# Layer-1 attention with V stationary and P streaming, the sums' reciprocals spread through memory

**Trace summary.** One profiled execution on the slowest core, in us unless ns is written; L12 is line 12 of the kernel. 1 busy time (PEld: TensorE's weight loads), 2 busy tenths in 40 slices (PEclk: granted clock), 3 DMA queues, 4 the chain that ended last, 5 costly groups with the idle time before them and its releaser, 6 DMA issues.

```text
span 1308.3 us, 19807 instructions
## 1 busy us (share of the span) xinstructions
PE 1187.3 (91%) x7254; PEld 1035.8 (79%) x7254; DVE 993.3 (76%) x1832; ACT 628.5 (48%) x1130; POOL 321.5 (25%) x284
## 2 busy tenths in 40 slices
PE   6699998677859996989689999999999999999998
PEld 6588886466648885677589999999999999999877
DVE  4667775578677886995578788887878878787885
ACT  4477775256411111543356555555555555555541
POOL 2566664576100000000312121120201212011132
PEclk9799999799879998899799999999999999999989
DMA  5000000443100002000301011010111101101001
GB/s 209 1 1 0 0 0 1 121 133 106 39 17 1 0 0 74 13 1 0 109 15 44 25 40 42 25 54 17 34 36 33 50 25 33 38 29 33 25 9 57
DMA packets 23472, 48.74 MB, mean 37 GB/s; under 512 B 2768, under 2 KB 5712, under 8 KB 23392
## 3 DMA queue, kind: packets, MB, share of 16 engines
q1 hardware_dynamic: 20800, 39.22, 9.5%
q0 software_dynamic: 2592, 8.46, 2.3%
HBM read 41.70 MB, written 5.96 MB: 36 GB/s over the span
## 4 chain that ended last, share of the span: by engine, by line
PE 48%; DVE 3%; ACT 1%; DMA 0%; issue 0%; SPq 0%; DVEq 0%
PE ps L31 15%; PE ps L32 15%; PE ps L33 15%; PE ps L1864 2%; PE ps L1800 1%; DMA raw_in<-in_Wqkv 0%; DVE E L2164 0%; DVE stats L2128 0%; DVE X L2075 0%; DVE T L2033 0%; DVE xh L2090 0%; DVE XTl L2095 0%; PE ps L1875 0%; DVE Pl L2174 0%; PE ps L1894 0%
## 5 line engine op out<-in xcount | busy, mean ns | idle before, releaser
L550 POOL TENSOR_TENSOR PTl<-PT,PTh 128x512 fp32r<-128x512 f32 x64 | 82.5, 1290 | 61.7 <-ACT PTh L478 61.7
L2049 DVE TENSOR_TENSOR QT1l<-T,QT1h 128x512 fp32r<-128x512 f32 x64 | 95.9, 1498 | 1.2 <-ACT QT1h L1950 1.2
L2019 ACT ACTIVATE ATh<-ps 128x512 fp32r<-128x512 f32 x64 | 38.4, 599 | 98.8 <-PE ps L1864 98.8
L1944 ACT ACTIVATE SW<-ps 64x512 f32<-64x512 f32 x128 | 75.9, 593 | 18.7 <-DVE T L2033 16.2
L1996 ACT ACTIVATE E<-ps 128x512 f32<-128x512 f32 x64 | 38.3, 598 | 94.1 <-PE ps L33 94.0
L1687 POOL TENSOR_TENSOR Wi0l<-stage,Wi0h 128x768 fp32r<-128x768 f32 (+1 forms) x18 | 31.2, 1736 | 205.3 <-ACT Wi0h L1682 205.3
L1687 POOL TENSOR_TENSOR Wi1l<-stage,Wi1h 128x768 fp32r<-128x768 f32 x16 | 29.7, 1855 | 200.3 <-ACT Wi1h L1682 200.3
L31 PE MATMUL ps<-XTh,Wi0h 128*128 128x256 f32 x256 | 75.9, 296 | 0.0
L1950 ACT ACTIVATE QT1h<-T 128x512 fp32r<-128x512 f32 x64 | 40.4, 631 | 72.5 <-DVE T L2044 72.5
L31 PE MATMUL ps<-XTh,Wi1h 128*128 128x256 f32 x256 | 75.1, 293 | 0.0
L32 PE MATMUL ps<-XTl,Wi0h 128*128 128x256 f32 x256 | 73.1, 286 | 0.0
(11 more groups left out here) (351 smaller groups left out, 4209.9 us busy)
## 6 DMA issues: line engine op xcount, KB each, us to landing
stage<-in_Wqkv SPq DMA_DIRECT2D x30, 384.0 KB, 3.2
stage<-in_Wo SPq DMA_DIRECT2D x28, 256.0 KB, 3.0
ctx_in<-in_ctx SPq DMA_DIRECT2D x8, 256.0 KB, 6.0
X<-in_x SPq DMA_DIRECT2D x1, 2048.0 KB, 11.4
w_down_quantized<-H SPq DMA_DIRECT2D x8, 256.0 KB, 2.1
wdT<-w_down_quantized SPq DMA_DIRECT2D x2, 1024.0 KB, 6.3
out_x<-X SPq DMA_DIRECT2D x8, 256.0 KB, 2.0
wq_in<-in_L_xattn_Wq SPq DMA_DIRECT2D x1, 1024.0 KB, 13.3
```

What stands on the lines that cost most here:

```text
L550: pool.tensor_tensor(by_group(PTs[1], g), by_head(PT[:, g % 2]), by_group(PTs[0], g).bitcast(F32), ALU.subtract).then_inc(pt_lo, 1)
L1944: act.activation(SW[to * HF:(to + 1) * HF], psQ(half)[(1 - to) * HF:(2 - to) * HF], ACT.Copy)\
L2019: act.activation(AT[0][:, u], psA.rearrange("p (j n) -> p j n", j=J1), ACT.Copy).then_inc(S["at_hi"], 1)
L2049: dve.tensor_tensor(QT[1][:, at], T[:], QT[0][:, at].bitcast(F32), ALU.subtract)\
```

**Starting point.**

| what | before |
|---|---|
| median of 3 runs | 1311.87 us (1310.13 to 1312.57) |
| profiled execution, its time and its span | 1310.09 us, 1308.3 us |
| PE busy | 1187.3 us (91%) |
| DVE busy | 993.3 us (76%) |
| ACT busy | 628.5 us (48%) |
| POOL busy | 321.5 us (25%) |
| granted TensorE clock, mean | 0.957 |

**Task.**

```python
q = apply_rope(q)                      # x @ Wq, 32 heads
k = apply_rope(k)                      # context @ Wk, 8 heads
logits = jnp.einsum('btkgd,bTkd->bkgtT', q, k).astype(jnp.float32)
logits = logits * ATTN_MULT
logits = MAX_ATTN_VAL * jnp.tanh(logits / MAX_ATTN_VAL)
logits = jnp.where(m, logits, -1e+30)
weights = jax.nn.softmax(logits, axis=-1)
attn = jnp.einsum('bkgtT,bTkd->btkgd', weights, v)
attn = attn.reshape(b, t, h * d)
return attn @ Wo
```

**Modification.** V becomes the stationary operand and P streams past it, 512 columns at a time. The weighed result then already has the head's columns on the partitions, and the transposes fall away. The softmax's sums are made by a stationary block of ones (8 columns) in two matmuls. They lie along the free axis, so their reciprocals must reach all partitions: ScalarE copies the sums out, a transfer spreads row 0 over 64 partitions, VectorE takes the reciprocals, a transfer stores them in memory, a third loads them to all 128 partitions, and VectorE multiplies. The output product runs two steps behind. The sums and the weighing stand last in TensorE's step. The sums take the bank of the scores. The splitting of weights moves to one slice a step, and GpSimd's part waits for the keys' high half. The tail's order changes accordingly.

```diff
 # TensorE
+                def weigh(s, u):
+                    if first_step(s):
+                        pe.wait_ge(S["preset"], 1)
+                    pe.wait_ge(S["p_lo"], s + 1)
+                    pe.matmul(psD, ones[:], Ph[:], start=True, stop=False)
+                    pe.matmul(psD, ones[:], Pl[:], start=False, stop=True).then_inc(S["sum_psum"], 1)
+                    need(pe, S["a_ready"], s - 1)
+                    mm3(pe, psO(s), V[0][:, u], V[1][:, u], Ph[:], Pl[:], True, True).then_inc(S["pv_psum"], 1)
 
                 def body(g, n, b, s, last_group):
                     u, pp = b % 2, b // 2 % 2
                     pe.wait_ge(S["q_lo"], s + 2 - u)
                     pe.wait_ge(S["k_lo"], s + 1)
+                    need(pe, S["sum_out"], s)
                     mm3(pe, psS, ...)
                     if follows(s, 1):
                         project_kv(n2, b2)
+                    if s >= 2:
+                        output(s - 2)
                     if follows(s, HALVES):
                         project_q(n3, pair, half, 0)
                         turn_k(s + 1)
                         project_q(n3, pair, half, 1).then_inc(S["q_psum"], 1)
-                    pe.wait_ge(S["p_lo"], s + 1)
-                    pe.wait_ge(S["at_lo"], s + 1)
-                    for j in range(J1):
-                        p = slice(j * P, (j + 1) * P)
-                        last = mm3(pe, psV[:, j // 2, j % 2], Ph[:, p], Pl[:, p], V[0][:, u], V[1][:, u], True, True)
-                    last.then_inc(S["pv_psum"], 1)
-                    if not first_step(s):
-                        output(n0, 1 - u, pp0, (0, 1))
-                    pe.wait_ge(S["a_ready"], s + 2)
-                    for j in range(J1):
-                        last = pe.transpose(psA[:, j * P:(j + 1) * P], A[:, j], ident[:])
-                    last.then_inc(S["at_psum"], 1)
-                        output(n0, 1 - u, pp0, (2, 3)).then_inc(S["y_psum"], 1)
+                    weigh(s, u)
 # ScalarE
                     if follows(s, 1):
                         v_high(s + 1, 1 - u)
+                    for group, w in plan(g, b):
+                        split_hi(act, group, group % 2, w)
+                    if follows(s, 1):
                         k_high(s + 1)
+                    sums_out(s)
                     if follows(s, 2):
                         q_high(s + 2, ahead // 2 % 2, ahead % 2)
-                    for w in (ffn_plan if last_group else plan).get(b, []):
-                        split_hi(act, g + 1, 1 - n, w)
+                    if s:
+                        turned_high(s - 1)
-                    act.wait_ge(S["at_psum"], s + 1)
-                    act.activation(AT[0][:, u], psA.rearrange("p (j n) -> p j n", j=J1), ACT.Copy).then_inc(S["at_hi"], 1)
 # VectorE
+                def over(s):
+                    dve.wait_ge(S["sum_spread"], 16 * (s + 1))
+                    dve.reciprocal(spread[:], spread[:]).then_inc(S["over_ready"], 1)
+                def normalize(s):
+                    dve.wait_ge(S["pv_psum"], s + 1)
+                    dve.wait_ge(S["over_loaded"], 16 * (s + 1))
+                    need(dve, S["at_hi"], s)
+                    dve.tensor_tensor(A[:].rearrange("p j e -> p (j e)"), psO(s), over_sums[:], ALU.mult)\
+                       .then_inc(S["a_ready"], 1)
...
+                    if s:
+                        over(s - 1)
-                    if follows(s, 2):
-                        q_first(s + 2, ahead % 2)
                     dve.wait_ge(S["tanh_ready"], s + 1)
                     dve.tensor_tensor(E[:]..., bias[:]..., ALU.add).then_inc(S["masked"], 1)
+                    if follows(s, 2):
+                        q_first(s + 2, ahead % 2)
...
                     if follows(s, 1):
                         k_low(s + 1)
-                    dve.wait_ge(S["pv_psum"], s + 1)
-                    dve.reciprocal(r, psV[:, :, :, E1]).then_inc(S["rden_ready"], 1)
-                    dve.tensor_tensor(A[:]..., psV[:, :, :, 0:E1], bcast(r, E1), ALU.mult).then_inc(S["a_ready"], 1)
+                    if s >= 2:
+                        add(s - 2)
+                    if s:
+                        normalize(s - 1)
                     if follows(s, 2):
                         q_low(s + 2, ahead // 2 % 2, ahead % 2)
-                    dve.wait_ge(S["at_hi"], s + 1)
-                    dve.tensor_tensor(AT[1][:, u], psA..., AT[0][:, u].bitcast(F32), ALU.subtract).then_inc(S["at_lo"], 1)
+                    if s:
+                        turned_low(s - 1)
 # the transfers of one step
+                    sp.wait_ge(S["sum_out"], s + 1)
+                    sp.dma_start(spread[:], sums[0:1, :].rearrange("o (p c) -> o p c", p=HALF_P))\
+                      .then_inc(S["sum_spread"], 16)
+                    sp.wait_ge(S["over_ready"], s + 1)
+                    sp.dma_start(den_row.rearrange("o (p c) -> (o p) c", p=HALF_P), spread[:])\
+                      .then_inc(S["over_stored"], 16)
+                    sp.wait_ge(S["over_stored"], 16 * (s + 1))
+                    need(sp, S["a_ready"], s)
+                    sp.dma_start(over_sums[:], den_row[0].partition_broadcast(P)).then_inc(S["over_loaded"], 16)
+                    at = s + SLICES + 1
+                    if s and at < G1 * SLICES + len(ffn_slices):
+                        load(sp, at // SLICES, [at % SLICES])
```

More of the change, by code:

```diff
@@ L58, in program @@
         w_ffn1 = nc.dram_tensor("w_ffn1_unpacked", (KC, P, D), F32, kind="Internal").ap()
+        den_row = nc.dram_tensor("den_row", (1, D), F32, kind="Internal").ap()
         w_ffn1_stored = nc.alloc_semaphore("w_ffn1_stored")
@@ L79, in program @@
             XTh, XTl = sb("XTh", [P, B, KC, P], F32R), sb("XTl", [P, B, KC, P], F32R)
-            layer1(nc, t, sem, ps, X, stats, mv, rstd, minus_half, ident, CTh, CTl, XTh, XTl, rope_k, rope_q, bias, w_ffn1, w_ffn1_stored)
+            layer1(nc, t, sem, ps, X, stats, mv, rstd, minus_half, ident, CTh, CTl, XTh, XTl, rope_k, rope_q, bias, w_ffn1, w_ffn1_stored, den_row)
 def layer0_setup(nc, t, sem, sb, ps, ident, X, stats, mv, rstd, minus_half, CTh, CTl):
@@ L1572 @@
 QK = W1 + E1
-VE = E1 + 2
+SUMS = 8
+HALF_P = P // 2
 MULT = 0.08838834764831845
@@ L1584, in rope_tables, with layer1 @@
     return np.stack([np.concatenate([c, c], 1), np.concatenate([-s, s], 1)], 1).astype(np.float32)
-def layer1(nc, t, sem, ps, X, stats, mv, rstd, minus_half, ident, CTh, CTl, XTh, XTl, rope_k, rope_q, bias, w_ffn1, w_ffn1_stored):
+def layer1(nc, t, sem, ps, X, stats, mv, rstd, minus_half, ident, CTh, CTl, XTh, XTl, rope_k, rope_q, bias, w_ffn1, w_ffn1_stored, den_row):
     with ExitStack() as here:
@@ L1604, in layer1 @@
         KTh, KTl = sb("KT1h", [P, P], F32R), sb("KT1l", [P, P], F32R)
-        V = [sb(f"V1{s}", [P, 2, VE], F32R) for s in "hl"]
+        V = [sb(f"V1{s}", [P, 2, E1], F32R) for s in "hl"]
         E = sb("E", [P, W1])
         Ph, Pl = sb("Ph", [P, W1], F32R), sb("Pl", [P, W1], F32R)
-        rden, A = sb("rden1", [P, J1]), sb("A1", [P, J1, E1])
-        AT = [sb(f"AT{s}", [P, 2, J1, P], F32R) for s in "hl"]
+        A = sb("A1", [P, J1, E1])
+        ones, sums = sb("ones", [P, SUMS], F32R), sb("sums", [SUMS, W1])
+        spread, over_sums = sb("spread", [HALF_P, W1 // HALF_P]), sb("over_sums", [P, W1])
+        AT = [sb(f"AT{s}", [P, J1, P], F32R) for s in "hl"]
         names = ("w_hi w_lo q_psum kv_psum q_one q_swapped q_two q_sum q_hi q_lo k_one k_two k_sum "
                  "k_psum k_hi k_lo v_hi v_lo s_psum tanh_ready masked "
-                 "exp_ready p_hi p_lo pv_psum rden_ready a_ready at_psum at_hi at_lo y_psum x_added preset stat_done "
+                 "exp_ready p_hi p_lo sum_psum sum_out sum_spread over_ready over_stored over_loaded pv_psum a_ready at_hi at_lo "
+                 "y_psum x_added preset stat_done "
                  "tables_loaded mask_loaded eps_added rstd_ready xh_ready xt_psum xt_hi xt_lo q_bias_steps mask_turned bias_ready "
@@ L1622, in layer1 @@
         psS = ps[:, 4, :]
-        psV = ps[:, 5:7, 0:2 * VE].rearrange("p c (j e) -> p c j e", e=VE)
-        psA = ps[:, 5, :]
+        psD = ps[0:SUMS, 4, :]
+        psO = lambda s: ps[:, 5 + s % 2, :]
         psY = ps[:, 7, :]
@@ L1629, in layer1, with plan @@
         slices = [(True, k) for k in range(KC)] + [(False, j) for j in range(J1)]
-        plan = {1: [0], 2: [1], 3: [2], 4: [3], 5: [4, 5], 6: [6, 7]}
+        def plan(g, b):
+            if g == G1 - 1:
+                return [(g, SLICES - 1)] if b == 0 else [(G1, b - 1)] if b <= KC else []
+            if b == 0:
+                return [(g, SLICES - 1)] if g else []
+            return [(g + 1, b - 1)]
         def steps(eng, body):
@@ L1649, in layer1 @@
         ffn_slices = range(KC)
-        ffn_plan = {1: [0], 2: [1], 3: [2], 4: [3]}
         def source(g, w):
@@ L1699, in preset @@
         def preset(dve):
-            for u in range(2):
```

(147 more changed lines are left out.)

**Predicted.** The prediction took TensorE to set the pace in steady layer-1 attention steps, so its savings and new waits count fully: 1311.9 - 32 + 49 + 6 + 3 = 1338 us, range 1322 to 1358.

**After the run.** Slower: a run takes 1.5% more time than it did.

The changed kernel took 1330.62 us (median of 4 runs, 1328.89 to 1332.34), the kernel before 1311.0 us beside it (4 runs, 1308.89 to 1312.57). The ratio is 1.0151, 95% interval 1.0128 to 1.0173: slower by 19.6 us.

What follows compares the result with a forecast made beforehand.

Steps and rivals of the forecast that it cites:

- TensorE saves 0.5 us a step, 32 us in all: Steady layer-1 attention steps: short weighing matmuls and transposes go, five 512-column matmuls come, saving 32 us over 64 steps.
- The scores wait 1.5 us for the queries' low half on 32 steps, 49 us: Even steps: high half follows the sums' copy, a 2.25 us path covered by only 0.72 us of weighing; adds 49 us.
- The scores wait 0.2 us on the other 32 steps: Other 32 steps: scores wait for the copy of the sums to free the shared bank, about 0.2 us, 6 us total.
- The trip of the sums through memory stays hidden: Steady steps: the trip spans most of a step and should stay hidden, apart from some 3 us.
- The trip costs some 3 us at the end and where VectorE starts late: Kernel end and steps VectorE starts late: the sums' trip through memory is not hidden there, adding some 3 us.
- The forecast's rival: Query halves ready before TensorE asks, as VectorE and ScalarE run further ahead; only the saving remains, 1282 us; faster 0.12.

**Why the prediction was right, and where its sizes were off.**

The forecast was slower, 1338 us in a range of 1322 to 1358, from 1311.9. It came out at 1330.6. The main cause of the measured outcome is the order in ScalarE's list: the high half of the queries stood behind the copy of the softmax's sums, and that copy waits for TensorE's matmuls at the end of the step. The scores of every second step then waited 1.40 us for the low half. With only these two operations of ScalarE exchanged, the kernel took 1305.25 us, 25.4 us less than with the change as it was made, and 0.5% less than the kernel before.

Point by point:

- TensorE saves 0.5 us a step, 32 us in all. Right, slightly low. With the sums moved to the bank of the keys and values (a bank is a part of PSUM, the memory that matmuls write to), an odd step took 9.14 us against 9.69 before: 0.55 us, 35 us over 64 steps.
- The scores wait 1.5 us for the queries' low half on 32 steps, 49 us. Right in mechanism and a little high: 1.40 us (918.10 less 916.70), 45 us. I had set the two activations end to end at 0.60 us each; in the trace the second starts 0.49 us after the first (916.22, 916.71). The low half with its handoffs, set at 0.86 us, took 0.75 (917.35 to 918.10).
- The scores wait 0.2 us on the other 32 steps, because the sums lie in the scores' bank and ScalarE must first copy them out. Right: moving the sums to another bank shortened those steps by 0.25 us, and the kernel by 7.5 us.
- The trip of the sums through memory stays hidden. Right as the change was made: with the three transfers and the reciprocal left out, the steps from 3 to 57 took 537.32 us against 538.41. It is hidden only behind the other wait, though. With the high half first and the sums' bank moved, leaving the trip out took those steps from 510.26 to 497.12 us. The Trainium skill, in "DMA: Bandwidth & Descriptors", section on the anatomy of one DMA, gives a transfer a fixed cost of about 2.0 us whatever its size (for transfers that GpSimd issues). The 2 KB transfers here, issued by SyncE, landed after 1.7 us in the median, close to it, but a few only after 3.0 to 3.4 us.
- The trip costs some 3 us at the end and where VectorE starts late. Right for the end alone (3.1 us, below), low for the whole: without the trip the kernel took 1322.84 us, 7.8 us less.
- The end of the kernel got no other term. This is the part of the sum that was off most: the stretch from the last scores to the end grew by 7.6 us. Of this, 3.1 us are the last trip (the run without it had 39.09 us there against 42.18). The output product runs two steps behind instead of one, so three products stand behind the last scores instead of two. That is one product more, twelve matmuls of 0.23 us, 2.8 us, against 0.55 us saved in the weighing and the transposes; this share is read from the lists and not tested alone. Some 2 us stay unnamed.
- What the sum left out: just before the last scores VectorE also has the last layer's work, and there the steps had been 10.27 us long before, with VectorE busy for 9.12 us of them instead of 7.93. The stretch from step 57 to 63 got 1.7 us shorter.

Put together, the steps cost 45 + 8 - 35 = 18 us by these measures where the forecast had 49 + 6 - 32 = 23, and everything else, start, last steps and tail, cost 22.3 - 18 = 4 us where it had 3. That these two agree is luck: the tail's 7.6 us, which the sum had too small, and the shorter stretch before it, which the sum did not have, offset each other. The medians lie 19.6 us apart, 2.7 us less than the spans of the two profiled runs, and the forecast started from 1311.9 us where the kernel before took 1311.0 beside the change; so it came out 7 us above the measured time.

The forecast's rival, that ScalarE and VectorE would run far enough ahead for the saving to come through at 1282 us, did not happen. ScalarE did stand ready, 1.62 us idle ahead of the sums' copy, but the high half stood behind that copy in its list. To get near 1282 us took three edits: with the high half first, the sums in the other bank and no trip, the kernel took 1280.8 us, and that kernel leaves the softmax's normalization out. With the first two alone, which keep it, the kernel took 1296.4 us.

**What to carry to other kernels.**

An engine's list runs in order, so a small operation that waits for the end of another engine's step holds back whatever stands behind it. When work moves to the end of TensorE's step, go through the lists of the other engines for what TensorE needs first in the next step, and put that ahead of the copy. A saving on the busiest engine counts only as far as nothing it waits for has lost the cover that the removed work gave: here 3.3 us of output and transposes had stood between the weighing and the next scores, and none stood there after.

**What the runs showed of the hardware.**

- Copying 8 partitions of 512 elements out costs ScalarE what 128 partitions do: 588 ns in the mean for the sums, 599 ns for the tanh's 128x512 input. The weight load of 8 columns is short, 0.09 us against 0.19 us for 128.
- VectorE's subtraction for the queries' low half, two inputs in SBUF, took 1498 ns in the mean before, when GpSimd's subtraction of the weights often ran beside it (the row below is of the page before), 712 ns after the change moved GpSimd's work, and 1.04 us where the two overlapped again, in the run with the high half ahead of the sums' copy. Before, between 690 and 1240 us, it took 0.68 us each of the 14 times that GpSimd's did not run and 1.84 us in the mean of the 43 times that it did. The Trainium skill, in "GPSIMD Engine Reference", section "Key points", says that GpSimd shares its SBUF interfaces with VectorE and contends with VectorE's instructions that have two SBUF inputs; the durations agree. It gained the change nothing measurable, since TensorE hardly waited there before (2.8 us in 13 waits between 690 and 1280 us).

```profile
L2049 DVE TENSOR_TENSOR QT1l<-T,QT1h 128x512 fp32r<-128x512 f32 x64 | 95.9, 1498 | 1.2 <-ACT QT1h L1950 1.2
```

- The 2 KB spread of the sums lands after 1.7 us in the median, but now and then 3.0 to 3.4 us after its issue, though the kernel has issued no other transfer in the 5 us before (issued at 853.36 us, read at 856.39, in the run with the high half first and the sums in the other bank). In all seven such cases of that run a 16 KB packet of the queue q8, which the profile calls instruction, starts 0.95 to 1.26 us after the issue, and in none of the 57 others; at 853.36 the spread's last packets start when that packet ends, at 855.24. The link is read from the trace: no run changed these packets alone.
